# An explicit upper bound on the row numbers of every indirect row gather

**Profile.** One profiled execution on the slowest core, in us unless ns is written; L12 is line 12 of the kernel. 1 busy time (PEld: TensorE's weight loads), 2 busy tenths in 40 slices (PEclk: granted clock), 3 DMA queues, 4 the chain that ended last, 5 costly groups with the idle time before them and its releaser, 6 DMA issues.

```text
span 937.5 us, 22321 instructions
## 1 busy us (share of the span) xinstructions
PE 782.7 (83%) x6823; PEld 682.9 (73%) x6823; DVE 485.5 (52%) x2186; ACT 311.0 (33%) x530; POOL 685.2 (73%) x723
## 2 busy tenths in 40 slices
PE   0698887898888987888997898888987888987897
PEld 0587776787777776777786787777776777876787
DVE  7564555455555555554455455555555554554541
ACT  3633333333333333333233333333333333333320
POOL 4877777777777777777777777777777777777770
PEclk9889999989999999999799989999999999899995
DMA  5132222222222222222222222222232222222211
GB/s 155 38 64 53 52 63 50 52 63 50 52 63 50 52 63 51 51 63 51 50 63 50 52 63 50 52 63 50 52 63 51 51 63 50 51 63 52 50 41 52
DMA packets 46257, 53.11 MB, mean 57 GB/s; under 512 B 20635, under 2 KB 34038, under 8 KB 46244
## 3 DMA queue, kind: packets, MB, share of 16 engines
q0 software_dynamic: 22656, 34.84, 18.8%
q1 hardware_dynamic: 23588, 18.11, 6.6%
HBM read 50.50 MB, written 2.40 MB: 56 GB/s over the span
## 4 chain that ended last, share of the span: by engine, by line
POOL 62%; issue 23%; DMA 11%; PE 2%; POOLq 0%; SPq 0%; DVE 0%; ACT 0%; DVEq 0%
POOL gathered L299 62%; DMA gathered<-h_rows,idx 6%; DMA idx<-src_half 4%; PE ps_l L591 1%; DMA x_sb<-x_in 1%; PE ps_g L591 0%; PE ps_l L461 0%; DMA h_rows<-h_sb 0%; POOL tmp_n L309 0%; POOL h_sb L313 0%; SPq L253 0%; POOLq L82 0%; DVE stats L616 0%; POOLq L198 0%; PE ps_ag L496 0%
## 5 line engine op out<-in xcount | busy, mean ns | idle before, releaser
L299 POOL DMA_INDIRECT gathered<-h_rows,idx x708 | 676.8, 956 | 220.2 <-issue 215.5
L510 PE MATMUL ps_g<-h_part,pick 125*128 125x288 bf16 x2450 | 359.1, 300 | 0.0
L703 DVE TENSOR_TENSOR msg<-ps_l,gathered 128x384 f32<-128x384 f32 x202 | 112.6, 558 | 407.2 <-issue 292.4
L510 PEld LDWEIGHTS ps_g<-h_part,pick 125*128 125x128 bf16 x2450 | 248.8, 107 | 64.3
L374 ACT COPY stackT<-ps_t 122x512 bf16<-122x512 bf16 x202 | 118.2, 585 | 457.7 <-PE ps_t L470 453.1
L485 PEld LDWEIGHTS ps_l<-w_sb,relu 97*128 97x128 f32 x1616 | 217.7, 196 | 5.5
L485 PE MATMUL ps_l<-w_sb,relu 97*128 97x96 f32 x1616 | 212.8, 275 | 0.0
L692 DVE TENSOR_SCALAR pick<-srcx 125x256 bf16<-125x256 f16 x1250 | 204.8, 241 | 5.1
L496 PE MATMUL ps_ag<-hot,msg 128*96 128x32 f32 x1616 | 168.7, 249 | 44.5 <-DVE aggT L731 44.4
L496 PEld LDWEIGHTS ps_ag<-hot,msg 128*96 128x96 f32 x1616 | 159.3, 170 | 53.2 <-issue 52.0
L470 PE MATMUL ps_t<-ident_b,stack 128*122 128x128 bf16 x808 | 84.2, 228 | 82.3 <-DVE stack L671 80.6
(11 more groups left out here) (73 smaller groups left out, 125.3 us busy)
## 6 DMA issues: line engine op xcount, KB each, us to landing
gathered<-h_rows,idx POOLq DMA_INDIRECT x708, 2.5
nat<-attr_half SPq DMA_DIRECT2D x51, 136.0 KB
srcb<-src_rows SPq DMA_DIRECT2D x50, 125.0 KB
out_rows<-h_sb SPq DMA_DIRECT2D x5, 234.4 KB
idx<-src_half SPq DMA_DIRECT2D x51, 8.0 KB
x_sb<-x_in SPq DMA_DIRECT2D x2, 336.0 KB
h_rows<-h_sb SPq DMA_DIRECT2D x2, 336.0 KB
dst_sb<-dst_tiles SPq DMA_DIRECT2D x1, 408.0 KB, 5.3
```

The costliest lines, as they stand in the source:

```text
L299: pool.indirect_dma_start(g_sb[k][:, j, :], None, h_dram[:, :], bass.IndirectOffsetOnAxis(ap=idx_sb[k][:, j:j + 1], axis=0)).then_inc(gath ...
L510: last = mm(ps[:, 0:NPARTS * D], pick[k][:, c, at * TILE:(at + 1) * TILE], h_part[:, c].rearrange("p n f -> p (n f)"), start=(c == 0), sto ...
L703: v.tensor_tensor(msg[s % 2][:, :, :], ps_l2[s % 2][:, 0:BLOCK * D].rearrange("p (j f) -> p j f", j=BLOCK), g_sb[k][:, q * BLOCK:(q + 1) * ...
```

**Old kernel.**

| what | value |
|---|---|
| median of 3 runs (lowest to highest) | 939.36 us (939.12 to 941.29) |
| span of the profiled execution | 937.5 us |
| PE busy | 782.7 us (83%) |
| PE weight loads busy | 682.9 us (73%) |
| DVE busy | 485.5 us (52%) |
| ACT busy | 311.0 us (33%) |
| GpSimd (POOL) busy | 685.2 us (73%), 723 instructions |
| gather DMAs | 708, landing 2.5 us after issue |
| chain that ended last | POOL 62%, issue 23%, DMA 11%, PE 2% |

**Task.**

```python
h = jnp.maximum(_layernorm(x, axis=-1), 0.0)
# in the layer, with h as its x:
w = jax.nn.relu(edge_attr @ W1.T + b1) @ W2.T + b2
msg = w * h[src]
agg = jax.ops.segment_sum(msg, dst, num_segments=3125)
out = x + jax.nn.relu(h @ Ws.T + bs + agg @ Wn.T + bn)
```

**Change tried.** The row numbers, the order of the instructions and all waits stay as they are. The gather of the side path for edges outside their window (`gather_tile`) isn't changed.

```diff
                 for j in range(tiles):
                     pool.indirect_dma_start(
                         g_sb[k][:, j, :], None, h_dram[:, :],
-                        bass.IndirectOffsetOnAxis(ap=idx_sb[k][:, j:j + 1], axis=0)
-                    ).then_inc(gathered[HALF * k + j // BLOCK], 16)
+                        bass.IndirectOffsetOnAxis(ap=idx_sb[k][:, j:j + 1], axis=0),
+                        bounds_check=N - 1, oob_is_err=False).then_inc(gathered[HALF * k + j // BLOCK], 16)
```

**Forecast.** GpSimd's 708 gathers, one every 1.25 us, were taken to bound the kernel. Comparing and placing the bound at 15 to 20 ns each added 11 to 14 us, ending at about 950 us; the forecast was 948 us, range 928 to 985.

**Outcome.** Slower: a run takes 4.3% more time than it did.

With the bound on every gather and the report off the kernel takes 980.25 us (979.01 to 980.82, 4 runs) where the kernel before takes 939.24 us (937.43 to 941.29, 4 runs): a ratio of 1.0434, with a 95% interval of 1.0417 to 1.0451, or 41.0 us more.

A forecast was written before the change was run, and what follows sets the result against it.

The forecast's parts named there:

- the gathers bound the kernel: GpSimd's 708 gathers follow each other every 1.25 us, 0.94 us busy, filling 897 of the span's 937.5 us.
- each ns on a gather counts 708 times: Any change to one gather's time enters the total 708 times: 10 ns more each are 7 us, or 0.75%.
- a comparison of the row numbers: In GpSimd's work, 128 row numbers may be compared with the bound at each gather; no row prices it.
- an instruction to place the bound: In the gap between two gathers, an added instruction may put the bound in place; no row prices it.
- the two cost 10 to 30 ns together: Per gather, comparing many rows at once plus placing the bound: 1 to 3% of 956 ns.
- the forecast of 948 us: Whole kernel: the predicted time, range 928 to 985 us; slower by over 0.3% had chance 0.41.
- The prediction's own sum, about 950 us: Whole kernel: 708 x 15 to 20 ns, so 11 to 14 us more, ending at about 950 us.
- between 928 and 985 us: Whole kernel: the predicted range around 948 us; it left out the row-by-row comparison of 128 ns a gather.
- a comparison row by row at 1 ns each: Inside each gather: 128 ns a gather and 91 us in all, held unlikely and left out of the range.
- the bound might be a field which was filled and compared before as well: In the gather instruction: nothing added, time stays at 939 us; chance of within 0.3% was 0.36.
- the small loss: Whole kernel: 11 to 14 us more from comparing and placing the bound; chance of slower by over 0.3% 0.41.
- switching the report off might save a step that each gather had until now: In each gather: an error step of 50 ns left out, 35 us earlier, 904 us; chance of faster 0.23.

**Why the prediction was right on the side and wrong on the size.**

The main cause of the measured outcome, 980.25 us against 939.24 us: GpSimd takes 53 ns longer on the median gather (997 instead of 944 ns) and 59 ns on average, because the gather has a bound. 708 gathers one behind the other carry this straight to the end: their busy time grew by 41.6 us, the kernel by 41.0 us. It is shown by the four combinations of the two arguments: the report switched off without a bound took 940.54 us, the bound with the report on 990.27 us, both together 980.25 us, and neither 939.24 us.

- That the gathers bound the kernel, one every 1.25 us with nearly no wait for anyone, and that each ns on a gather counts 708 times: right. The idle time between gathers, 220 us in all, did not change, and the 41.6 us that the gathers took longer came out as 41.0 us of the kernel's time.
- That the change might add two things, a comparison of the row numbers and an instruction to place the bound: the instruction is there, 708 MOVEs of 29 ns. Work inside the gather was added too; that it is a comparison no trace shows.
- That the two cost 10 to 30 ns together, with a sum of 708 times 15 to 20 ns, 11 to 14 us: this is the step that failed. The cost of a gather was mis-sized. No row had a price, and a few per cent of the gather's length was a guess. The price was 53 ns on the median and 59 ns on the mean, some three times the 15 to 20 ns, and the kernel lost 41 us where the forecast of 948 us stood for 9. The prediction's own sum, about 950 us, was no better, and no reason is given why the forecast lies below it.
- That the time would lie between 928 and 985 us: it did, but by luck. 985 us would be 65 ns on each gather (46 us over 708 gathers), and the prediction works out nothing between 30 ns and the 128 ns that it leaves out of the range.
- That placing the bound would add to the cost: wrong. With the bound put into a register once, and the 708 MOVEs gone, the kernel took 981.47 us and the gap between two gathers was still 0.30 us. The MOVE ran inside a gap that was there anyway; all of the price is in the gather.
- That a comparison row by row at 1 ns each is unlikely: it did not come. With gathers of 64 rows the bound's price was 39 instead of 53 ns by the medians, about 0.2 ns a row and the rest fixed. But a part of the price does grow with the rows, and the forecast's sum has no such term.
- That the bound might be a field which was filled and compared before as well, leaving 939 us, was held nearly as likely as the small loss: wrong. Without the bound the median gather is 53 ns shorter.
- That switching the report off might save a step that each gather had until now, ending at 904 us: wrong for this change. Without a bound there was nothing to save: 940.54 us with the report off against 940.12 us with it on. Only with a bound does it save, 16 ns on the median gather and 9 to 10 us of the kernel (990.27 against 980.25 us).

What GpSimd does in those 53 ns isn't seen in any trace. The Trainium skill (Perfetto Trace Analysis, the section on DMA instructions of GpSimd) says that the reported end of such an instruction is when the last of its processors has written its descriptors, not when the data have moved. The trace agrees as far as it goes: the gather got longer, while the median time from its end to the landing hardly moved, 1,515 ns before and 1,529 ns after. By that rule the added work lies ahead of the last descriptor's writing; that it is the comparison itself is inferred, not shown.

**What to carry to other kernels.**

An optional check on an instruction that runs hundreds of times on the engine that sets the pace is paid each time: here a bound cost 5.6% of a gather of 128 rows (53 of 944 ns), so leave it out where the row numbers are known to be in range. If it must stay, switching the report off gave nearly a fifth of the price back; whether numbers out of bounds may pass in silence is then to be decided first. An extra instruction in the trace is not yet the cost: these 708 MOVEs sat in a gap that is as long without them. For a term that no row prices and that counts hundreds of times, the guess should span all that lies between "some ns" and "a ns a row" (here 10 to 128 ns a gather, of which 53 came), and the forecast should say why it stands at one end of that.

**What the runs showed of the hardware.**

- A gather of 128 rows of 384 bytes by GpSimd takes 944 ns in the median and one of 64 rows 903 ns (one trace each, not measured together): 41 ns for 64 rows more, or 0.64 ns a row, and by these two points the rest is fixed. With the gap of 0.30 us, one starts about every 1.25 and every 1.21 us (median and gap added).
- A bound adds 53 ns to a gather of 128 rows and 39 ns to one of 64 with the report off, and 69 ns (1,013 against 944) to one of 128 with the report on. The report off alone changes nothing (944 ns).
- Gathers that run over 30 ns above their median nearly all lie beside VectorE's `pick` instructions (123 of 126 with the bound and the report off, 45 of 49 without either); that these are the cause is not shown.
- The gap of 0.30 us between gathers holds a MOVE of 29 ns without growing.
- A MOVE into a register that nothing reads did not appear in the executed program, so it can't be used as a probe of its own cost.
